# Deformable sampling: 32-row matmuls, the image turned between the pieces, and a sum moved to TensorE

## The edit

The image rows are filled in two halves straight from x, the pieces go by rows instead of by groups, and the first half's offsets stand before the last three pieces. Three of the four image turns move between VectorE's copies; the taps are turned and summed in two parts (11 and 21 rows). The `wx` weights are made in runs of 2, 4 and 2 tiles. A sampling matmul reads only the 32 rows of its group, and four 256-column zero matmuls follow in tiles 1 to 6. The last sum (3 to 1) is done by three accumulating matmuls against the identity instead of reduce and transpose; VectorE does all sums of 6 to 3, GpSimd those of 12 to 6 but for the last tile's, which VectorE does. The zero matmuls behind the normalisation go from 7 to 2, those ahead of the positions from 8 to 14.

```diff
@@ -601,8 +601,11 @@
 PIECE = BANK // SHIFT_W
 PIECES = [(y, min(PIECE, H - y)) for y in range(0, H, PIECE)]
 TILE_ROWS = P // W
-WARM_ROWS, WARM_OFFSETS, WARM_TAIL = 7, 8, (3, 4)
-THREE_POOL = (1, 3, 5)
+WARM_ROWS, WARM_OFFSETS, WARM_TAIL = 2, 14, (3, 4)
+WARM_SAMPLES, WARM_COLS = 4, 256
+TURNED_BETWEEN = 3
+X_RUNS = (slice(0, 2 * P), slice(2 * P, 6 * P), slice(6 * P, N))
+ROWS_FIRST = H // 2 - SIDE
 WINDOW = TILE_ROWS + 2 * OFF_SCALE
 ROWS_SUMMED = WINDOW // 4
 
@@ -636,7 +639,6 @@
         weighed = [sb(f"weighed{i}", [P, WINDOW, GROUPS, GROUP_DIM]) for i in range(2)]
         six = [sb(f"six{i}", [P, WINDOW // 2, GROUPS, GROUP_DIM]) for i in range(2)]
         three = [sb(f"three{i}", [P, ROWS_SUMMED, GROUPS, GROUP_DIM]) for i in range(2)]
-        kv_t = [sb(f"kv_t{i}", [P, C]) for i in range(2)]
         front = ps("front", [P, HALVES, BANK])
         samples = [ps(f"samples{i}", [P, 2, BANK]) for i in range(2)]
         kv_ps = [ps(f"kv_ps{i}", [P, BANK]) for i in range(2)]
@@ -644,7 +646,7 @@
         names = ("rows_ready", "xhat_ready", "piece_done", "piece_act", "piece_dve", "u_done", "u_out", "u_turned",
                  "off_done", "tanh_done", "pos_link", "pos_done", "diag_done", "xs_done", "ys_done", "tanh_loaded", "gap_done", "wx_link",
                  "wx_done", "wy_link", "wy_done", "quads_in", "img_done", "sampled", "weighed_done", "six_done",
-                 "three_done", "kv_t_done", "kv_turned", "kv_out")
+                 "three_done", "kv_turned", "kv_out")
         S = {n: sems(f"{tag}_{n}") for n in names}
         q = Parts(f"{tag}_q", bufs["parts"][0], lambda h: samples[0][:, h, :], q_scale, sems)
 
@@ -652,8 +654,12 @@
         k_runs = [slice(a * P, b * P) for a, b in zip((0, *K_TILES), K_TILES)]
         k_from = [front[:, 0, :], front[:, 1, 0:k_runs[1].stop - BANK], samples[1][:, 0, 0:P]]
         k = Parts(f"{tag}_k", bufs["parts"][1], lambda h: k_from[h], 1.0, sems, k_runs)
-        ALL_PIECES = [(g, y, n) for g in range(GROUPS) for y, n in PIECES]
+        ALL_PIECES = [(g, y, n) for y, n in PIECES for g in range(GROUPS)]
+        PIECES_FIRST = GROUPS * sum(y < H // 2 for y, _ in PIECES)
         BANKS = 4
+
+        def xs_of(i):
+            return front[:, i % 2, 0:X_RUNS[i].stop - X_RUNS[i].start]
 
         def piece_bank(k):
             return samples[k % BANKS // 2][:, k % 2, :]
@@ -669,20 +675,23 @@
 
             norm.tensor(pe, kv_ps[0][0:C, 0:2], front[:, 0, :])
             keep_clock(pe, warm, kv_ps[1][:], WARM_ROWS)
-            pe.wait_ge(S["rows_ready"], 1)
-            for m, (g, y, n) in enumerate(ALL_PIECES):
-                if m >= BANKS:
-                    pe.wait_ge(S[("piece_act", "piece_dve")[m % 2]], (m - BANKS) // 2 + 1)
-                for j in range(SHIFTS):
-                    ins = pe.matmul(piece_bank(m)[32 * j:32 * j + 32, 0:n * SHIFT_W].rearrange("p (y x) -> p y x", x=SHIFT_W),
-                                    wq_groups[:, g, :], img_rows[:, y:y + n, j:j + SHIFT_W],
-                                    start=True, stop=True, skip_group_check=True)
-                ins.then_inc(S["piece_done"], 1)
-
-
-            pe.wait_ge(S["piece_act"], (len(ALL_PIECES) + 1) // 2)
-            pe.wait_ge(S["piece_dve"], len(ALL_PIECES) // 2)
-            for i in range(HALVES):
+            def pieces(of):
+
+                for m in of:
+                    g, y, n = ALL_PIECES[m]
+                    pe.wait_ge(S["rows_ready"], 1 if y + n <= H // 2 else HALVES)
+                    if m >= BANKS:
+                        pe.wait_ge(S[("piece_act", "piece_dve")[m % 2]], (m - BANKS) // 2 + 1)
+                    for j in range(SHIFTS):
+                        ins = pe.matmul(piece_bank(m)[32 * j:32 * j + 32, 0:n * SHIFT_W].rearrange("p (y x) -> p y x", x=SHIFT_W),
+                                        wq_groups[:, g, :], img_rows[:, y:y + n, j:j + SHIFT_W],
+                                        start=True, stop=True, skip_group_check=True)
+                    ins.then_inc(S["piece_done"], 1)
+
+            def offsets(i, taken):
+
+                pe.wait_ge(S["piece_act"], (taken + 1) // 2)
+                pe.wait_ge(S["piece_dve"], taken // 2)
                 for s in range(OFF_STEPS):
                     for g in range(GROUPS):
                         ins = pe.matmul(front[32 * g:32 * g + 32, i, :].rearrange("p (y x) -> p y x", x=W), w_off[:, s, :],
@@ -690,6 +699,10 @@
                                         start=(s == 0), stop=(s == OFF_STEPS - 1), skip_group_check=True)
                 ins.then_inc(S["u_done"], 1)
 
+            pieces(range(PIECES_FIRST + 1))
+            offsets(0, PIECES_FIRST)
+            pieces(range(PIECES_FIRST + 1, len(ALL_PIECES)))
+            offsets(1, len(ALL_PIECES))
 
             for i in range(HALVES):
                 pe.matmul(samples[0][:, i, :], qk_weights[:, 0].rearrange("p a b -> p (a b)"), xhat[:, half(i)], start=True,
@@ -705,41 +718,54 @@
                                     rows[:, y, :], start=True, stop=True, skip_group_check=True)
             ins.then_inc(S["ys_done"], 1)
 
-            for i in range(HALVES):
+            for i, run in enumerate(X_RUNS):
                 pe.wait_ge(S["diag_done"], i + 1)
-                pe.matmul(front[:, i, :], const["blocks"], diag[:].rearrange("p y x -> p (y x)")[:, half(i)],
+                if i >= 2:
+                    pe.wait_ge(S["wx_link"], i - 1)
+                pe.matmul(xs_of(i), const["blocks"], diag[:].rearrange("p y x -> p (y x)")[:, run],
                           start=True, stop=True).then_inc(S["xs_done"], 1)
 
             def turn_samples(t):
-                pe.wait_ge(S["kv_t_done"], t + 1)
+
+                pe.wait_ge(S["three_done"], t + 1)
                 if t == 0:
                     pe.wait_ge(S["gap_done"], 1)
-                pe.transpose(kv_ps[t // 4][0:C, (t % 4) * P:(t % 4 + 1) * P], kv_t[t % 2][:], ident).then_inc(S["kv_turned"], 1)
+                for r in range(ROWS_SUMMED):
+                    ins = pe.matmul(kv_ps[t // 4][0:C, (t % 4) * P:(t % 4 + 1) * P],
+                                    three[t % 2][:, r].rearrange("p g c -> p (g c)"), ident,
+                                    start=(r == 0), stop=(r == ROWS_SUMMED - 1), skip_group_check=True)
+                ins.then_inc(S["kv_turned"], 1)
 
             def k_run(i):
 
                 pe.wait_ge(S["kv_out"], i + 1)
                 if i == 0:
-                    pe.wait_ge(S["wx_link"], HALVES)
+                    pe.wait_ge(S["wx_link"], len(X_RUNS))
                 pe.matmul(k_from[i], qk_weights[:, 1].rearrange("p a b -> p (a b)"), kv[:, k_runs[i]], start=True, stop=True
                           ).then_inc(k.product_done, 1)
 
             pe.wait_ge(q.rest_done, HALVES)
             pe.wait_ge(S["img_done"], GROUPS)
             for t in range(CHUNKS):
-                pe.wait_ge(S["wx_done"], t // (CHUNKS // HALVES) + 1)
+                pe.wait_ge(S["wx_done"], sum(run.start <= t * P for run in X_RUNS))
                 for two in range(2):
                     n = t * 2 + two
                     if n >= 2:
                         pe.wait_ge(S["weighed_done"], n - 1)
                     for g in range(2):
+                        rows = slice(32 * (two * 2 + g), 32 * (two * 2 + g) + 32)
                         ins = pe.matmul(samples[two][:, g, 0:WINDOW * GROUP_DIM].rearrange("p (r c) -> p r c", c=GROUP_DIM),
-                                        wx[:, t * P:(t + 1) * P],
-                                        img[:, two * 2 + g, window_start(t):window_start(t) + WINDOW, 0:GROUP_DIM],
+                                        wx[rows, t * P:(t + 1) * P],
+                                        img[rows, two * 2 + g, window_start(t):window_start(t) + WINDOW, 0:GROUP_DIM],
                                         start=True, stop=True)
                     ins.then_inc(S["sampled"], 1)
                 if t >= 2:
                     turn_samples(t - 2)
+                if 1 <= t < CHUNKS - 1:
+                    if t == 1:
+                        pe.wait_ge(S["wx_link"], 2)
+                    for _ in range(WARM_SAMPLES):
+                        pe.matmul(front[:, 1, 0:WARM_COLS], warm[:, 0:P], warm[:, 0:WARM_COLS], start=True, stop=True)
                 if t == CHUNKS - 2:
                     k_run(0)
             turn_samples(CHUNKS - 2)
@@ -764,14 +790,14 @@
             act.wait_ge(*q_scale_in)
             for h in range(HALVES):
                 q.first(act, h)
-            act.wait_ge(S["off_done"], 1)
+            act.wait_ge(S["off_done"], 2)
             act.activation(off[:], off[:], ACT.Tanh).then_inc(S["tanh_done"], 1)
 
-            for i in range(HALVES):
+            for i, run in enumerate(X_RUNS):
                 act.wait_ge(S["xs_done"], i + 1)
-                act.activation(wx[:, half(i)], front[:, i, :], ACT.Abs, bias=minus_x).then_inc(S["wx_link"], 1)
```

(81 more changed lines are left out.)

## The program it belongs to

```python
xt = x.reshape(b, c, n).transpose(0, 2, 1)          # x is normalised first
q = xt @ Wq.T
qg = _group(q, b, h, w)                              # 4 groups of 24 channels
off = conv(qg, Woff1) + conv(qg, Woff2)              # 5x5 and 11x11, 'SAME', 2 channels out
offsets = jnp.tanh(off) * OFF_SCALE                  # OFF_SCALE = 4
xg = _group(xt, b, h, w)
by, bx = jnp.meshgrid(arange(h), arange(w), indexing='ij')
kv = jax.vmap(_bilinear)(xg, by[None] + offsets[:, 0], bx[None] + offsets[:, 1])
kvf = _ungroup(kv, b, h, w)
k, v = kvf @ Wk.T, kvf @ Wv.T
# then softmax attention of 8 heads of 12 channels, projection and residual
...
x = x + _L0(_gn(x)); x = x + _L1(_gn(x)); x = x + _L2(_gn(x)); x = x + _L3(_gn(x))
```

## Where the time went without the edit

| | before |
|---|---|
| median of 3 runs | 392.77 us (392.04 to 394.51) |
| profiled execution | 393.25 us, span of its slowest core 391.2 us |
| spans of the cores | 385.3 to 391.2 us, granted clock 0.967 to 0.980 |
| busy over the span | PE 349.3 us (89%), DVE 303.2 (77%), ACT 205.2 (52%), POOL 46.9 (12%) |
| L736 sampling matmuls, DVE L862 weighing | 64 of 415 ns, 16 of 755 ns |
| stretch of the stage, first normalisation to first stack | about 132 to 186 us |

### One profiled run, no edit

The page is one execution under the profiler, slowest core; times in us unless marked ns, Lnnn a source line. Parts: engine busy times, 40 slices in busy tenths (PEclk is TensorE's granted clock), DMA queues, the critical chain, the costliest instruction groups (busy, mean ns, idle before and its releaser), DMA issues. The chain is left out here.

```text
span 391.2 us, 7130 instructions; the slowest of 8 cores (385.3 to 391.2 us)
## 1 busy us (share of the span) xinstructions
PE 349.3 (89%) x2881; PEld 161.4 (41%) x2887; DVE 303.2 (77%) x554; ACT 205.2 (52%) x251; POOL 46.9 (12%) x81
## 2 busy tenths in 40 slices
PE   7998999999989799998998999999896799979993
PEld 2455333333333253564554333333332333335683
DVE  4576999999970538787678999999912499998882
ACT  2362777876778224402444776777774369630311
POOL 7960000000000000175000000000000300000000
PEclk9999999999999699999999999999998699996998
DMA  7297000000010010000692000000000999910001
GB/s 187 51 240 169 3 0 3 3 1 3 4 34 15 0 42 3 0 0 3 157 230 46 1 3 3 1 3 2 3 3 2 102 123 124 122 14 0 2 3 42
DMA packets 42824, 17.04 MB, mean 44 GB/s; under 512 B 38344, under 2 KB 40040, under 8 KB 42792
## 3 DMA queue, kind: packets, MB, share of 16 engines
q1 hardware_dynamic: 42456, 16.32, 24.9%
q10 hardware_dynamic: 336, 0.27, 0.3%
HBM read 6.96 MB, written 0.68 MB: 20 GB/s over the span
## 5 line engine op out<-in xcount | busy, mean ns | idle before, releaser
L476 DVE TENSOR_REDUCE l_maxima<-l_banks 128x1 f32<-128x512 f32 x256 | 162.0, 679 | 13.6 <-PE l_banks L304 11.9
L451 ACT ACTIVATE l_probs<-l_scores 128x1024 f32<-128x1024 f32 x128 | 127.8, 1025 | 46.4 <-PE l_scores L328 46.4
L340 PE MATMUL l_banks<-l_probs,v_ext_sb 128*32 128x256 f32 x1024 | 81.4, 391 | 0.3 <-ACT l_weighed L445 0.3
L328 PE MATMUL l_scores<-q_swapped_sb,k_swapped_sb 64*128 64x512 f32 x138 | 54.1, 454 | 4.3 <-DMA q_swapped_sb<-l_shift 2.9
L304 PE MATMUL l_banks<-k_stack_sb,q_stack_sb 64*128 64x512 f32 x128 | 50.4, 456 | 0.7 <-DVE k_stack_sb L470 0.7
L304 PE MATMUL l_banks<-k_swapped_sb,q_swapped_sb 64*128 64x512 f32 x128 | 49.8, 454 | 0.2
L328 PE MATMUL l_scores<-q_stack_sb,k_stack_sb 64*128 64x512 f32 x118 | 47.4, 459 | 2.5 <-ACT l_probs L451 2.5
L340 PEld LDWEIGHTS l_banks<-l_probs,v_ext_sb 128*32 128x32 f32 x1024 | 20.4, 108 | 41.7 <-ACT l_probs L451 23.9
L328 PEld LDWEIGHTS l_scores<-q_swapped_sb,k_swapped_sb 64*128 64x128 f32 x138 | 21.7, 184 | 30.6 <-issue 22.3
L563 POOL TENSOR_TENSOR two_heads_sb<-l_turned,l_inv 128x96 f32<-128x96 f32 x16 | 5.6, 349 | 215.0 <-DVE l_inv L509 215.0
L328 PEld LDWEIGHTS l_scores<-q_stack_sb,k_stack_sb 64*128 64x128 f32 x118 | 18.6, 184 | 30.2 <-issue 18.0
(11 more groups left out here) (261 smaller groups left out, 448.5 us busy)
## 6 DMA issues: line engine op xcount, KB each, us to landing
toeplitz_sb<-taps_rows SPq DMA_DIRECT2D x4, 1152.0 KB, 21.0
q_swapped_sb<-q_stack_sb SPq DMA_DIRECT2D x16, 256.0 KB, 5.5
k_swapped_sb<-k_stack_sb SPq DMA_DIRECT2D x16, 256.0 KB, 5.9
w_conv_sb<-conv SPq DMA_DIRECT2D x1, 432.0 KB, 6.6
x_quads_sb<-xhat_sb SPq DMA_DIRECT2D x4, 96.0 KB
out<-x_sb SPq DMA_DIRECT2D x2, 192.0 KB, 2.1
w_sb<-w SPq DMA_DIRECT2D x2, 144.0 KB, 5.2
proj_sb<-proj SPq DMA_DIRECT2D x16, 18.0 KB
```

What stands on the lines that cost most here:

```text
L328: ins = pe.matmul(scores[u % 2][:, i, :], rows(1, h)[:, c * P:(c + 1) * P], rows(0, h)[:, half(i)], start=True, stop=True)
L340: ins = pe.matmul(pv[32 * j:32 * j + 32, 0:QUARTER], v_ext[:, c, h, :], probs[:, u % PROBS, j * QUARTER:(j + 1) * QUARTER], start=(c == 0) ...
L451: act.activation(probs[:, u % PROBS, :], scores[u % 2][:].rearrange("p i n -> p (i n)"), ACT.Exp).then_inc(S["exp_done"], 1)
L476: ins = dve.tensor_reduce(maxima[:, h % 2, c, i:i + 1], ring[r % RING][:], AX.X, ALU.max)
```

## Measured

Faster: a run takes 0.72% less time than it did.

The changed kernel took 390.28 us (median of 13 runs, 389.14 to 392.39), the kernel before 393.73 us in 13 runs beside it: ratio 0.9928, 95% interval 0.991 to 0.9947. That is 2.8 us faster (2.1 to 3.5), where 2.2 were forecast: 390.6 was counted from 392.77, the median of three earlier runs of the kernel before. The parts of the forecast's sum did not come out like that, and this is what the rest is about.

What follows compares the result with a forecast made beforehand. The prediction took one core's serial chain (offsets, sampling weights, eight sampled tiles, second attention) as the bound. Front +0.2, loop -2.3, tail +0.2 gave -1.9 us, -2.2 with some front gain perhaps kept: 390.6 us, range 387.6 to 393.2.

Steps and rivals of the forecast that it cites:

- step on the front: From normalisation to start of sampling: positions 0.9 us earlier, turned by 14 zero matmuls and a third spread into 0.2 us later.
- third spread: On VectorE ahead of the two q remainders (1.40 us): named among the front's delays, with no size of its own.
- the lead: Start of the front: fewer zero matmuls and image rows in halves let the 48 piece matmuls begin about 1.2 us earlier.
- step on the loop: Eight sampled tiles: side-by-side 32-row matmuls and no VectorE reduce, tile 2.33 to 2.05 us, 2.3 us gained with faster first tile.
- step on the tail: Last tile: its turn on TensorE stands behind the second k matmul, which waits for three matmuls; 0.2 us later.
- strongest way to the other side: Loop: 32-row matmuls don't overlap, 0.7 us a tile over 2.33, about 398 us; slower by over 1% given 0.11.

## Looking back

### Why the prediction was right in the total and wrong in its parts

**What the change did.** It made the kernel 2.8 us faster (ratio 0.9928, 0.991 to 0.9947), and two separate things carry the 1.7 us of it that could be settled. In the changed stage a core that keeps its clock gains 0.70 us (48.54 to 47.85), the loop's gain less what front and tail give back. Another 0.97 us came from outside of the span between the first and the last instruction: the time above the longest core's span (the device time less that span) fell from 2.78 us (2.03 to 3.48) to 1.81 us (1.77 to 1.85). The cause shown for this part is the length of TensorE's program: with 104 more instructions of zero matmuls on TensorE and nothing of the change, the kernel before stood 1.80 us above its longest span, where without them it stood 2.64 in runs beside, and ran at a ratio of 0.9957 (0.9928 to 0.9986). The changed kernel has 134 matmuls and weight loads more than before (67 of each). In both of these longer kernels the last 16 KB block of instructions is loaded some 7 us ahead of the last instruction; in the kernel before it was loaded 2.2 to 2.3 us behind it, or not within the trace. That this place of the block is the way by which the length acts is argued, not shown.

**The sum over all runs.** The change of the stage on a core with its full clock plus that of the time above the span lies within the interval of what was measured for every variant, but not for the change itself:

| kernel | stage | above the span | sum | measured (interval) |
|---|---|---|---|---|
| changed loop alone | -1.64 | -0.99 | -2.6 | -2.3 (-3.5 to -1.0) |
| changed front alone | +0.92 | -0.95 | 0.0 | -0.1 (-1.0 to +0.8) |
| change with 8 for 14 zero matmuls | -1.87 | -0.98 | -2.9 | -2.7 (-3.9 to -1.5) |
| longer TensorE program alone | 0.0 | -0.84 | -0.8 | -1.7 (-2.8 to -0.5) |
| 32 rows alone (lower clock on all cores, their median) | +1.05 | +0.04 | +1.1 | +1.1 (-0.1 to +2.4) |
| the change | -0.70 | -0.97 | -1.7 | -2.8 (-3.5 to -2.1) |

(us; measured is the ratio's distance from 1 times the median of before.) The intervals are about 2 us wide, and the stage leaves out the cores that lost their clock: with the mean of all eight cores of a profile in its place, against the two profiles of before (-0.2 for the changed loop, -0.9 for the eight zero matmuls, -0.5 for the change) the sums of the variants lie within their intervals too. Some 1.1 us of the change's gain stays open. It lies within the cores' spans but not in the stage at full clock: the mean of the eight spans fell by 1.1 us to 386.9, 0.4 more than the stage, and the slowest core stood 1.7 us above that mean where before it stood 2.4. The longer program alone lowered the mean span by 0.62 us with an unchanged stage, so the place of the instruction blocks may account for part of it; which cores fall to the lower clock in an execution, and the slowest core's luck in it, for another. The spans of before come from a later comparison than those of the change, and the mean span of the same kernel differed by 0.5 us between two such comparisons (388.0 and 387.5), which adds to the doubt.

**The forecast's step on the front failed.** It said that the positions would come 0.9 us earlier, and that 14 zero matmuls on TensorE and a third spread on VectorE would turn this into 0.2 us later at the start of the sampling. The positions came 0.55 us earlier (19.95 against 20.50 behind the normalisation), and the remainders of q, behind which the sampling starts, ended 0.93 us later (25.07 against 24.14). The mechanism was named rightly: the matmuls that need the positions stood behind the zero matmuls on TensorE and started 1.2 us after the positions were ready. With eight zero matmuls they followed at once, and the stretch from the positions to the remainders of q took 3.98 us instead of 5.12.

Three sizes were wrong. First, the start that the forecast compared with: its rows came from the one core of eight that had lost 0.8 us to the lower clock ahead of the positions. There the positions' matmuls had started 21.36 us behind the normalisation, on the others at 20.55; after the change they start at 21.15, 0.2 us earlier than on that core but 0.6 later than on the seven. Counted from that one core the whole front is 0.1 us later (25.07 against 24.95), near the forecast; counted from the others it is the 0.93. Second, the third spread was put at nothing: behind the positions' matmuls VectorE has two spreads of 1.02 us where one took 0.68, and these 0.34 us are what is left over the 3.64 of before when the zero matmuls are out of the way (3.98). Third, the lead. The piece matmuls did begin 1.1 us earlier (0.71 against 1.79 behind the normalisation, forecast 1.2), but only some 0.55 us of that reached the end of the offsets; TensorE now waits for the copies twice, 0.31 and 0.69 us, and not once (0.69), which is 0.3 us of the loss.

**The step on the loop was right in mechanism and near in size.** The forecast was a gain of 2.3 us with the faster first tile; measured on a core at its full clock are 2.1, of which 1.63 are the loop (18.28 to 16.65) and 0.47 the first fill. The 32-row matmuls do run side by side: a tile's eight instructions took 0.77 to 1.07 us instead of 2.18. This agrees with the Trainium skill, TensorEngine Tiling (Array Packing), section Key Properties, by which different tiles of the array run weight loads and matmuls in parallel. The tile did not settle at 2.05 us but at 1.96 to 2.26, since TensorE's own row of three summing and four zero matmuls (0.90 and 0.60 us, where some 0.65 and 0.5 were forecast) stands ahead of the next tile's sampling; VectorE waited for it up to 0.6 us a tile, and 1.34 us for the last one, which stands behind the first k matmul. With the 32 rows as the one change the loop stayed at 17.9 to 18.4 us: VectorE's weighing, sum and reduce with GpSimd between them took 2.27 us a tile, and the last tile, at the lower clock, 3.2 to 3.9. So the rows alone left VectorE's 2.27 us standing, and the sum had to leave VectorE as well; what the moved sum gives without the rows was not tried.

**What the forecast left out in the loop is the clock.** On two of eight cores it fell from 2.4 to 1.2 GHz for a part of the loop (17.73 and 18.22 us), with the changed loop in the old front on four of eight, with eight zero matmuls for 14 on four of eight, with the 32 rows and no zero matmuls in the loop on all eight; in 32 cores of kernels with the old 128-row loop it never did. With the changed loop such a core took 17.7 to 19.5 us, where others took 16.65 and the kernel before 18.28: it gives back two thirds of the loop's gain or more, at worst more than all of it.

**The step on the tail was right in direction and too small.** The forecast was 0.2 us later, measured are 0.45 (4.73 to 5.18). The last tile's sum, 0.82 us where the transpose took 0.32, stands on TensorE behind the second k matmul, and the copies behind it move with it.

**The strongest way to the other side did not come.** It was that the 32-row matmuls would not overlap, with a time of about 398 us; they overlapped, and the kernel took 390.28.

**Why the total fitted.** The stage's sum was forecast as -1.9 us (-2.2 with some of the front's gain kept) and came out at -0.7; the 0.97 us above the span, of which the forecast had nothing, and the open 1.1 us filled the gap. That the total fitted is luck, as the account of the front was wrong, and what lies outside of the stage was not in it.

### What to carry to other kernels

Set the time beside the longest core's span before and after a change: where the distance moves, the change acted outside of the engines' work, and a variant with a few idle instructions more can test it. Zero matmuls that are to keep the clock stand in line with all else on TensorE: six too many cost 1.14 us here, so let them end when the data come for which the next matmul waits. Matmuls on fewer rows pay where TensorE sets the pace; here VectorE held the tile at 2.27 us until its last sum was moved. Look at the clock of every core afterwards: in the emptier loop it fell on all eight cores, and with four zero matmuls a tile still on two to four of eight. And read the rows of several cores before you add up a forecast, as one core may have lost time that the others kept.

### What the runs showed of the hardware

The length of TensorE's program moved the time by 0.84 us outside of the span of all instructions: 2.64 us above the span, and 1.80 with 104 more instructions. With the last block loaded 0.9 to 1.4 us behind the last instruction on five cores, in the kernel with the changed front alone, the time still stood only 1.83 us above the span, so the distance is not simply how late the block comes. That kernel's trace has only three matmuls and their three weight loads more on TensorE than the kernel before, so it does not take 104.

With the 32 rows alone the granted clock went from full to 0.70 in one stretch of 3 us and then to 0.50, and stayed near 0.50 for four such stretches, in each of which TensorE's row shows 3.00 us of matmuls. Where the zero matmuls stood among them, it came back to full within the loop on every core on which it had fallen (ten of 24 cores in three kernels).
